# A graph network's last stage: node n on partition n mod 128, rows times W1 split on chip in four overlapped chunks, count blocks as stationary operand

**Trace summary.** The page is one execution under the profiler, slowest core; times in us unless marked ns, Lnnn a source line. Parts: engine busy times, 40 slices in busy tenths (PEclk is TensorE's granted clock), DMA queues, the critical chain, the costliest instruction groups (busy, mean ns, idle before and its releaser), DMA issues. The chain is left out here.

```text
span 1622.5 us, 29405 instructions
## 1 busy us (share of the span) xinstructions
PE 1326.1 (82%) x5915; PEld 660.6 (41%) x5915; DVE 1137.5 (70%) x3261; ACT 760.4 (47%) x1071; POOL 946.9 (58%) x877
## 2 busy tenths in 40 slices
PE   1499989999999999999999989997367676740899
PEld 1333333333333333333333333332156565630566
DVE  7157767777776676777667766775488999867783
ACT  0134333344343343443344334443499999923462
POOL 5377777777777777777777777775044444420000
PEclk9999989999998999999999989998588989865798
DMA  1344545555554554555455544453388888701000
GB/s 53 84 127 129 133 115 133 128 131 133 132 132 112 132 133 128 132 133 132 115 129 133 133 126 125 124 132 97 93 208 208 211 210 209 182 3 40 3 8 11
DMA packets 253117, 195.94 MB, mean 121 GB/s; under 512 B 186342, under 2 KB 194189, under 8 KB 253091
## 3 DMA queue, kind: packets, MB, share of 16 engines
q1 hardware_dynamic: 212691, 116.15, 31.6%
q10 hardware_dynamic: 14544, 52.96, 8.3%
q0 software_dynamic: 25856, 26.53, 7.8%
HBM read 138.54 MB, written 56.99 MB: 121 GB/s over the span
## 5 line engine op out<-in xcount | busy, mean ns | idle before, releaser
L437 POOL DMA_INDIRECT Z<-h_tab,idx x808 | 800.1, 990 | 273.8 <-issue 259.8
L580 PE MATMUL ps_tot<-hot_t,B_win 64*128 64x512 f32 x404 | 388.2, 1092 | 0.0
L471 DVE TENSOR_SCALAR hot_key<-iota_key,key 128x800 bf16<-128x800 int16 x808 | 361.3, 447 | 0.0
L617 PE MATMUL ps_cnt<-hot_key,hot_lo 128*128 128x416 bf16 (+1 forms) x1616 | 332.5, 366 | 0.0
L617 PEld LDWEIGHTS ps_cnt<-hot_key,hot_lo 128*128 128x128 bf16 x1616 | 163.3, 106 | 301.8 <-issue 203.6
L543 ACT ACTIVATE ZT<-ps_z 128x512 f32<-128x512 f32 x202 | 110.2, 594 | 369.1 <-PE ps_z L587 369.1
L592 PE MATMUL ps_tot<-ZT,w_edge 128*128 128x512 f32 x404 | 208.7, 641 | 39.2 <-ACT ZT L543 37.2
L550 ACT ACTIVATE count<-ps_cnt 128x416 f32 (+1 forms) x404 | 183.7, 509 | 102.3 <-DVE ps_cnt L483 90.0
L470 DVE TENSOR_SCALAR hot_lo<-iota_lo,lo_f 128x128 bf16<-128x128 int16 x808 | 224.0, 277 | 2.0
L558 ACT ACTIVATE tot<-ps_tot 128x512 f32<-128x512 f32 x202 | 120.7, 598 | 214.5 <-PE ps_tot L580 214.5
L498 DVE BATCH_NORM_STATS2 stats<-tot 128x512 f32 (+1 forms) x200 | 137.7, 689 | 111.8 <-ACT tot L558 110.8
(11 more groups left out here) (167 smaller groups left out, 1049.8 us busy)
## 6 DMA issues: line engine op xcount, KB each, us to landing
total_d<-tot ACTq DMA_DIRECT2D x101, 512.0 KB
Z<-in_edge_attr SPq DMA_DIRECT2D x201, 128.0 KB
d_row<-in_dst SPq DMA_DIRECT2D x100, 256.0 KB, 4.1
Ft<-total_d SPq DMA_DIRECT2D x100, 256.0 KB, 3.9
Ct<-total_d SPq DMA_DIRECT2D x100, 256.0 KB, 4.6
Z<-h_tab,idx POOLq DMA_INDIRECT x808
B_win<-b_tab SPq DMA_DIRECT2D x101, 32.0 KB
idx<-in_src SPq DMA_DIRECT2D x100, 4.0 KB
```

Of the source, the lines that this page charges most:

```text
L437: pool.indirect_dma_start(Z[:, u, s, 0:F], None, h_tab[:, :], bass.IndirectOffsetOnAxis(ap=idx[:, u, s:s + 1], axis=0)).then_inc(gathered[ ...
L471: done = nc.vector.tensor_scalar(hot_key[:, h, s, :], iota_key[:, :], key[:, u, 1, 4 * h + s:4 * h + s + 1], None, ALU.is_equal)
L580: return nc.tensor.matmul(ps_tot[h][:, :], B_win[:, place, :], edges, start=False, stop=stop)
L617: last = nc.tensor.matmul(ps_cnt[h][k][:, :, :], hot_lo[:, h, s, :], hot_key[:, h, s, a0 * WINH:b0 * WINH], start=(s == 0), stop=(s == 3))
```

**Timings so far.**

| | us |
|---|---|
| time, median of 3 runs (1620.46 to 1627.44) | 1626.9 |
| span of the profiled execution | 1622.5 |
| the loop over the edges ends, about | 1200 |
| the loop over the messages ends, about | 1434 |
| first block of the part that changes | 1437.1 to 1474.1 |
| store of the rows and barrier | 1474.1 to 1481.2 |
| load, split and first widened counts | 1481.2 to 1507.4 |
| products with the counts, to the end of the span | 1507.4 to 1622.5 |

**Task.**

```python
edge_index = jnp.stack([src, dst])
h = jnp.maximum(_layernorm(x, axis=-1), 0.0)
x = x + _L0_gnn_ref(h, edge_attr_64, src, dst, L0_gnn_W_full, ...)
h = jnp.maximum(_layernorm(x, axis=-1), 0.0)
x = x + _L1_gnn_ref(h, edge_index, edge_weight, 0, L1_gnn_W, L1_gnn_b)

# _L0_gnn_ref
    total = jnp.concatenate([atom_src, atom_dst, nbr_fea], axis=1)
    total = batch_norm(total @ W_full + b_full, bn1_g, bn1_b)
    filter_fea, core_fea = jnp.split(total, 2, axis=1)
    nbr_msg = jax.nn.sigmoid(filter_fea) * jax.nn.softplus(core_fea)
    atom_update = jax.ops.segment_sum(nbr_msg, edge_dst, num_segments=atom_in_fea.shape[0])
    return jax.nn.softplus(atom_in_fea + batch_norm(atom_update, bn2_g, bn2_b))

# _L1_gnn_ref
    deg = jax.ops.segment_sum(jnp.ones_like(src, dtype=x.dtype), dst, num_segments=n)
    dis = jnp.where(deg > 0, jax.lax.rsqrt(jnp.maximum(deg, 1)), jnp.zeros_like(deg))
    norm = dis[src] * dis[dst]
    h = x @ W
    msg = h[src] * norm[:, None]
    out = jax.ops.segment_sum(msg, dst, num_segments=n) + b
```

**Modification.**

- Node n moves to partition n mod 128, tile n div 128, with 25 tiles of 128 (3,200 places, the last 75 empty); the host lays x out so. The stores of `h_tab` and `b_tab` write one node's row (256 or 512 bytes) at a time where they wrote a partition's 25 rows in one piece.
- The first block works in four chunks (7, 6, 6, 6 tiles), between which VectorE, ScalarE and TensorE alternate. The scaled rows are turned by TensorE, multiplied by W1 there, and split into three bf16 terms (`G3`) as they leave PSUM; `g_tab`, its load and the barrier are gone. Softplus is written with the absolute value, and the inverse roots with ln and exp.
- The counts of 128 destinations are widened a tile at a time, in whole runs of 128 bytes, 12 blocks by VectorE and 13 by ScalarE, the first two tiles by ScalarE alone and early; five buffers hold them. Each 128x128 block is the stationary operand, the moving one is 192 columns of `G3`. VectorE adds the three terms straight from PSUM, scales and adds into the output. The products by W1 behind the sums are gone.

```diff
...
+    h_tab = nc.dram_tensor("h_tab", (NPAD, F), fp32).ap()
+    b_tab = nc.dram_tensor("b_tab", (NPAD + WINB, D), fp32).ap()
     total_d = nc.dram_tensor("total_d", (D, NG * GROUP), fp32).ap()
-    g_tab = nc.dram_tensor("g_tab", (N, F), fp32).ap()
+    g_tab = nc.dram_tensor("g_tab", (NPAD, F), fp32).ap()
 
...
-        count = sb("count", [P, HI, -(-(N + WINH) // 4) * 4], u8)
+        count = sb("count", [P, HI, NPAD], u8)
...
-                    sp.dma_start(X[:, :, :], x.rearrange("(p t) f -> p t f", t=NT)).then_inc(x_in, 16)
+                    sp.dma_start(X[:, :, :], x[:, :, :]).then_inc(x_in, 16)
...
-                    sp.dma_start(h_tab.rearrange("(p t) f -> p t f", t=NT), H[:, :, :]).then_inc(tabs_out, 16)
+                    sp.dma_start(h_tab.rearrange("(t p) f -> p t f", p=P), H[:, :, :]).then_inc(tabs_out, 16)
                     for c0, c1 in table_parts:
...
-                        sp.dma_start(b_tab[0:N, :].rearrange("(p t) f -> p t f", t=NT)[:, t0:t1, :], Brows[:, t0:t1, :]).then_inc(tabs_out, 16)
+                        sp.dma_start(b_tab[t0 * P:t1 * P, :].rearrange("(t p) f -> p t f", p=P), Brows[:, t0:t1, :]).then_inc(tabs_out, 16)
...
+        out_b = sb("out_b", [P, NT, F])
+        G3 = sb("G3", [P, NT, 3, F], bf16)
+        AHEAD = 2
+        NBUF = 5
+        cnt_b = sb("cnt_b", [P, NBUF, HI, P], bf16)
+        SPLIT = 12
...
-                            whole = N // P
-                            sp.dma_start(G[:, 0:whole, :], g_tab[0:whole * P, :].rearrange("(t p) f -> p t f", p=P)).then_inc(g_in, 16)
-                            sp.wait_ge(g_zero, 1)
-                            if N % P:
-                                sp.dma_start(G[0:N % P, whole, :], g_tab[whole * P:N, :]).then_inc(g_in, 16)
+                            settle(sp)
                             return
...
+                    def normed(c, t0, k):
+                        nc.vector.tensor_scalar(U[:, t0 * P:(t0 + k) * P], agg[:, t0 * P:(t0 + k) * P], ab[:, 0:1], ab[:, 1:2],
...
+                    def join(c, t0, k):
...
+                        nc.vector.tensor_scalar(nrow[:, 3, t0:t0 + k], rows[:, :, F], 1.0, None, ALU.max)
...
+                    def soft(c, t0, k):
...
+                    def rest(c, t0, k):
+                        v.wait_ge(hi_r, c + 1)
+                        nc.vector.tensor_tensor(T1[:, t0:t0 + k, :], g_product(c, k), G3[:, t0:t0 + k, 0, :], ALU.subtract).then_inc(rest_r, 1)
+
+                    def lowest(c, t0, k):
+                        v.wait_ge(mid_r, c + 1)
+                        nc.vector.tensor_tensor(G3[:, t0:t0 + k, 2, :], T1[:, t0:t0 + k, :], G3[:, t0:t0 + k, 1, :], ALU.subtract).then_inc(low_r, 1)
...
+                    normed(2, *parts3[2])
+                    join(1, *parts3[1])
+                    normed(3, *parts3[3])
+                    soft(0, *parts3[0])
...
+                    def cast(T):
+                        if T >= NBUF:
+                            v.wait_ge(o_ps, T - NBUF + 1)
+                        nc.vector.tensor_copy(cnt_b[:, T % NBUF, 0:SPLIT, :], count[:, 0:SPLIT, T * P:(T + 1) * P]).then_inc(cast_v, 1)
+
+                    def output(T, sums_at, scalar_reads):
+                        v.wait_ge(o_ps, T + 1)
+                        nc.vector.tensor_reduce(reds[:, T % 2, :], product(T).rearrange("p (k f) -> p f k", k=3), axis=AX.X, op=ALU.add).then_inc(o_read, 1)
+                        v.wait_ge(o_read, T + 1)
+                        nc.vector.scalar_tensor_tensor(out_b[:, T, :], reds[:, T % 2, :], dis[:, T:T + 1], out_b[:, T, :],
+                                                       ALU.mult, ALU.add).then_inc(o_sb, 1)
...
+                        for T in range(AHEAD, NT + 1):
+                            if T < NT:
+                                cast(T)
+                            output(T - AHEAD, None, None)
+                        for T in range(NT + 1 - AHEAD, NT):
+                            output(T, None, None)
...
+                    def cast(T, h0):
+                        if T >= NBUF:
...
+                        nc.scalar.activation(cnt_b[:, T % NBUF, h0:HI, :], count[:, h0:HI, T * P:(T + 1) * P], ACT.Copy).then_inc(cast_a, 1)
+
+                    cast(0, 0)
+                    a.wait_ge(nd, 5)
+                    nc.scalar.activation(mv2[:, 3:4], mv2[:, 2:3], ACT.Sqrt).then_inc(bn2_std, 1)
+                    a.preload_act_table_set("natural_log_exp_and_others")
+                    cast(1, 0)
+
+                    def logs(c, t0, k):
+                        at = (slice(None), slice(t0, t0 + k), slice(None))
+                        a.wait_ge(joined, c + 1)
+                        nc.scalar.activation(T2[at], T1[at], ACT.Abs).then_inc(abs_r, 1)
+                        a.wait_ge(abs_r, c + 1)
+                        nc.scalar.activation(T2[at], T2[at], ACT.Exp, scale=-1.0).then_inc(exp_r, 1)
+                        a.wait_ge(exp_r, c + 1)
+                        nc.scalar.activation(T2[at], T2[at], ACT.Ln, bias=1.0).then_inc(logs_r, 1)
...
+                    def turned(c, t0, k):
+                        a.wait_ge(gt_ps, c + 1)
+                        nc.scalar.activation(agg[0:F, t0 * P:(t0 + k) * P], g_transposed(c)[0:F, 0:k * P], ACT.Copy).then_inc(gt_sb, 1)
+
+                    def highest(c, t0, k):
+                        a.wait_ge(gp_ps, c + 1)
+                        nc.scalar.activation(G3[:, t0:t0 + k, 0, :], g_product(c, k), ACT.Copy).then_inc(hi_r, 1)
+
+                    def middle(c, t0, k):
+                        a.wait_ge(rest_r, c + 1)
+                        nc.scalar.activation(G3[:, t0:t0 + k, 1, :], T1[:, t0:t0 + k, :], ACT.Copy).then_inc(mid_r, 1)
...
+                    logs(1, *parts3[1])
+                    squares(0, *parts3[0])
+                    degrees(1, *parts3[1])
+                    spreads(0, *parts3[0])
...
+                        for T in range(AHEAD, NT):
+                            cast(T, SPLIT)
...
+                    def by_node(c, t0, k):
...
+                        for t in range(k):
+                            last = nc.tensor.transpose(gathered_rows(c, k)[:, t, :], U[:, (t0 + t) * P:(t0 + t + 1) * P], ident[0:F + 1, 0:F + 1])
+                        last.then_inc(v_ps, 1)
...
+                    def turn(c, t0, k):
...
+                        for t in range(k):
+                            last = nc.tensor.transpose(g_transposed(c)[0:F, t * P:(t + 1) * P], T2[:, t0 + t, :], ident[:, :])
+                        last.then_inc(gt_ps, 1)
...
+                    def times_w1(c, t0, k):
...
+                        for t in range(k):
+                            last = nc.tensor.matmul(g_product(c, k)[:, t, :], agg[0:F, (t0 + t) * P:(t0 + t + 1) * P], W1[:, :], start=True, stop=True)
+                        last.then_inc(gp_ps, 1)
...
                     def stage(general):
                         if not general:
-                            pe.wait_ge(split, 3)
-                            for c, t0, k in dchunks:
-                                n = k * NP
-                                pe.wait_ge(cvt_v, c + 1)
-                                pe.wait_ge(cvt_a, c + 1)
-                                if c >= 2:
-                                    pe.wait_ge(prod_sb, 2 * c - 2)
+                            pe.wait_ge(gt_sb, len(parts3))
+                            pe.wait_ge(low_r, len(parts3))
+                            for T in range(NT):
+                                if T >= 4:
+                                    pe.wait_ge(o_read, T - 3)
+                                pe.wait_ge(cast_a, T + 1)
+                                if T >= AHEAD:
+                                    pe.wait_ge(cast_v, T - AHEAD + 1)
                                 for t in range(HI):
-                                    last = nc.tensor.matmul(ps_hm[c % 2][:, 0:n], G_hm[:, t, :, :].rearrange("p k f -> p (k f)"),
-                                                            cnt_b[:, c % 2, t, 0:n], start=(t == 0), stop=(t == HI - 1))
-                                last.then_inc(prod, 1)
-                                if c == 0:
-                                    pe.wait_ge(split_done, 1)
-                                for t in range(HI):
-                                    last = nc.tensor.matmul(ps_l[c % 2][:, 0:n], G_l[:, t, :],
-                                                            cnt_b[:, c % 2, t, 0:n], start=(t == 0), stop=(t == HI - 1))
-                                last.then_inc(prod, 1)
-                                if c >= 1:
-                                    pe.wait_ge(prod_sb, 2 * c)
-                                    output_products(pe, *dchunks[c - 1])
-                            pe.wait_ge(prod_sb, 2 * len(dchunks))
-                            output_products(pe, *dchunks[-1])
```

(186 more changed lines are left out.)

238 lines of the change are left out of this document (67 added, 171 removed).

**Forecast.** It took VectorE's first-block chain with the 33.3 us trip behind it, then 115.1 us of nearly unbroken TensorE work, to set the end: 1626.9 - 29 - 46 + 5 = 1557 us, 1535 to 1590 in 8 of 10 cases.

**Outcome.** Run time went down by 5.7%.

The changed kernel takes 1534.61 us (median of 4 runs, 1526.01 to 1538.0) against 1626.57 us before: ratio 0.9428, 95% interval 0.9392 to 0.9464. The profiled execution has a span of 1536.2 us, 86.3 us under that of before.

| stretch | before | after |
|---|---|---|
| start to the first gather by the edges' sources | 64.1 us | 60.7 us |
| start to the rewritten part | 1437.1 us | 1436.2 us |
| from there to the first product with the counts | 70.3 us | 43.2 us |
| products with the counts, to the end of the span | 115.1 us | 56.8 us |

A forecast was written before the change was run, and what follows sets the result against it.

The forecast's parts named there:

- The products: Second part, products with the counts: 2.6 us a tile, 25 tiles 65 us, end 4: 69 against 115, gain 46.
- The stores of single rows: Start of the kernel: storing one row at a time was put at 5 us, added to the forecast time.
- The first part: First block up to the products, 70.3 us before: VectorE's work stays near 30 us, estimate 41 us, gain 29 us.
- The widening: Products: contiguous at 0.96 to 1.14 ns, VectorE about 1.7 us a tile plus 0.5 output, ScalarE 1.6; neither far behind.
- The f32 products: Second part: the f32 products by W1 go, 17.1 us on one of two lines.
- The rival that would have made it slower: Products: weight loads unhidden at the low clock, 194 us in place of 65, about 1686 us; slower given 0.02.

**Why the prediction was right in direction and too high.**

The main cause, outright: of the 86 us by which the profiled spans differ, 58 are in the products with the counts and 27 in the part ahead of them.

The 58 us are three things on TensorE, which was busy throughout in both kernels. The counts as stationary operand save 19 us: with the operands turned back the time from the first product to TensorE's last instruction grew from 53.4 to 72.6 us. The f32 products by W1 are gone, 100 instructions at 0.303 us, 30 us. And the slow starts behind them are gone, some 9 us: in the old trace five bf16 passes that followed f32 products took 5.5 to 6.8 us, where others took 4.15, and the mean clock was 0.86; now it is 1.00 from the second tile on. Three pieces of the old kernel's chain (start us, us, what):

```profile
1525.94 0.61 PE ps_o L1209 x2
...
1529.68 6.84 PE ps_hm L1357 x25
...
1544.32 4.14 PE ps_hm L1357 x25
```

Put back into the changed kernel with their old layout, the f32 products and the clock behind them cost 33.7 us. They took 0.245 us an instruction there; at the old 0.303 us it would be 5.8 us more, an estimate. The operands and the products were put back one at a time, never together.

The 27 us are the difference of two terms. Behind the old first block of 37.0 us stood 33.3 us of store, barrier, load, first widened counts and split, in which VectorE widened counts for 20.3 us; the new part has none of that behind it and is 6.2 us longer than the old block, 43.2 us. It stays that short only by the overlap of the chunks: with the chunks one after the other it took 75.0 us, more than the 70.3 us before the change. What the trip through memory and the old order of widening cost each, no run shows by itself.

- **The products were sized too high: this step failed.** The prediction scaled an old matmul to 87 ns for 192 columns, raised that to 100 to 110 ns in case the loads of the weights would not hide, 2.6 us a tile, and came to 65 us. Measured were 82.5 ns a pair, 2.06 us a tile, and 53.4 us for all 625 pairs, one slow first tile included. The loads hide: even behind 128 columns a pair took 60 ns, in the run with the operands turned back. This step is 12 of the 22 us by which the forecast of 1557 us lay too high.
- **The stores of single rows were given the wrong sign.** The prediction added 5 us for them at the start. They landed faster: the first gather began 3.5 us earlier, and the rewritten part 0.9 us earlier, 6 us of the 22. In the five other profiles with this start the first gather began at 54.0 to 60.7 us, in both with the old start at 64.1, and the rewritten part at 1428.2 to 1435.0 us, against 1437.1 and 1439.5. The piece of memory that a store writes at once did shrink, from 25 rows (12 in the table of 512-byte rows) to one; the tile also went from 125 partitions to 128, and with that the share of the DMA engines in use rose from three tenths to nine tenths (rows below). That the partitions are the cause is borne out by the load of x, whose pieces kept their length: VectorE got it at 6.08 us and not at 9.28. No run changed the partitions of the stores alone.
- **The first part was sized nearly right.** Forecast 41 us, measured 43.2. Its reading, that VectorE's 30 us set the length, needs a condition: with the chunks one after the other VectorE was busy 33.5 us of 75.0. It holds only because the other engines' work lies beside it.
- **The widening was no limit, as forecast.** Forecast were 2.2 us a tile on VectorE and 1.6 on ScalarE; measured 1.6 (0.95 for the widening, 0.64 for the output) and 1.59, against TensorE's 2.06. It was not far from being one: reading every 25th byte again made ScalarE the slowest engine at 3.13 us a tile and cost 20 us.
- **The f32 products were counted as gone, but not why they were dear.** They went; a good part of their price was the old layout of nodes. With columns side by side they took 0.18 us in the old kernel and not 0.303, and the old kernel 14.5 us less; put into the changed kernel they cost 10.3 us side by side and 33.7 us with the old distance, the slow starts included. The Trainium skill says on "SBUF — State Buffer", in "Door 1: The DMA port swizzle", that SBUF has lines of 16 bytes, that an access which crosses to a new line each time pays a penalty, and that f32 can stride four elements for free. The columns here lay 100 bytes apart, and the traces agree (0.245 against 0.107 us, 0.303 against 0.18).
- **The rival that would have made it slower** (loads that do not hide behind 192 columns at the low clock, 0.31 us a pair, 1686 us) did not come, and not only because the clock was full from the second tile on. In the first 3.0 us of products, at a clock of 0.50, 21 loads began, so a pair took about 0.15 us: the loads hid at the low clock too. The 0.31 us that the prediction gives an old 375-column matmul at the low clock is not in the row it names (6.10 us for 25 is a mean of 0.24), but the trace has it: the loads of that pass began 0.31 us apart.

By the profiles these steps make 16 of the 22 us: 12 and 6, less the 2 us by which the first part was longer. The rest is scatter between runs: the profiled run of the changed kernel took 1538.0 us where its median is 1534.61, and the profile of the kernel before, with a span of 1622.5 us, is that of a run some 2.6 us under the 1626.9 us from which the forecast started (an estimate: a span of 1536.2 us went with a time of 1538.0 us).

**What to carry to other kernels.**

When one operand of a product changes with every pass anyway, let it be the stationary one and put all terms of the other beside each other as moving columns: time went by columns here, and a half-filled array cost as much as a full one. Before an f32 product is called dear, look at how its stationary operand lies in memory, and at the clock of what runs after it; with one line of layout changed the old kernel took 14.5 us less. A limit that falls uncovers the next one, so price the helper engines in the new layout too: with the strided reads kept, the new products would have waited for ScalarE.

**What the runs showed of the hardware.**

A tile on 125 partitions moved at 105 to 143 GB/s in most of the slices that a store fills, one on 128 at 217 to 291 GB/s with far shorter pieces. DMA tenths and GB/s in 40 slices of 28 to 62 us, the stores of the two tables, before and then after:

```profile
DMA  0000333323310000000013333332032323332000
GB/s 0 0 0 0 105 105 128 143 113 136 143 68 0 0 0 0 0 0 0 0 51 87 123 130 123 130 137 123 29 87 101 137 123 123 137 123 101 18 0 0
```

```profile
DMA  0000399991000000000006995000039990001167
GB/s 0 0 0 0 67 219 218 218 217 26 0 0 0 0 0 0 0 0 0 0 0 192 290 290 154 0 0 0 0 114 291 290 286 22 0 0 5 5 145 173
```

The Trainium skill says on "DMA: Bandwidth & Descriptors", in "Why a DMA increments its semaphore by 16 and not by 1", that a transfer uses the largest number of engines up to 16 that divides the slowest dimension of both its sides. By that page an estimate is 5 engines for 125 and 16 for 128; the share of about 0.3 before (5 of 16 is 0.31) and 0.9 after agrees.

Faster data did not always help. VectorE got x 3.2 us earlier, and an operation on 25 elements a partition then took 13.65 us and not 10.18: in both kernels it ended when GpSimd's fill of `agg` did, at 21.6 and 21.3 us. Whether it waited for GpSimd no run tested. The operation before the change, then the rows after it:

```profile
11.14 10.18 DVE L257 TENSOR_SCALAR row<-row 125x25 f32<-125x25 f32 x1
```

```profile
6.08 1.82 DVE L258 TENSOR_REDUCE row<-X 128x25 f32<-128x1600 f32 x1 [1.90 <-DMA X<-in_x]
7.94 13.65 DVE L259 TENSOR_SCALAR row<-row 128x25 f32<-128x25 f32 x1
18.74 2.81 POOL L239 MEMSET agg<- 65x3264 f32 x1
```

Widening bytes to bf16 cost VectorE 0.62 ns an element in whole runs (0.95 us for 1536), 1.03 ns at a stride of 25 with 128 columns, and 1.85 ns in the kernel before with three times 125. The old kernel's last chunk, which widened 125 columns once and not three times, took 1.06 ns (1.99 us for 1875), so the higher price goes with the three, and not with 125 columns or the old kernel; why stays open. ScalarE took 0.96 ns, and 1.9 ns with the stride.

```profile
1593.07 1.99 DVE L1280 CAST cnt_b<-count 128x1875 bf16<-128x1875 uint8 x1 [2.51 <-PE ps_l L1363]
```
